# Piece 3 read last: a new order of input loads and of VectorE's layer-norm work in a fused attention and mixture-of-experts kernel

## The chip, the cores and the metric

The kernel runs on all eight cores of one Trainium2 chip. Each core works on its own tokens and no core waits for another. The metric is the device time of one execution in microseconds, which is that of the slowest core. Two runs of the kernel before the change took 46.45 and 48.3 us (median 47.38 us). A third execution was profiled: it took 46.34 us, and its slowest core, core 7, spans 44.6 us from the first to the last instruction. Times inside the profile count from the start of that span.

## The reference, cut to what matters

The input is `x`, 4 sequences of 1024 tokens with 128 channels. It goes through two residual steps.

```python
h = jnp.tanh(layernorm(x) @ W1.T + b1_)           # xn = layernorm(x)
s = h @ W2.T + b2_
e = jnp.exp(s - max_over_the_sequence(s))
x = x + cumsum(e * xn) / cumsum(e)                # running weighted mean along the sequence
xf = layernorm(x)
logits = l2norm(xf) @ l2norm(gate_w).T            # 16 experts, the best 8 by sigmoid, weights normalized
y = sum over the experts of weight * (silu(xf @ w_gate) * (xf @ w_up)) @ w_down
x = x + y + (silu(xf @ sw_gate) * (xf @ sw_up)) @ sw_down
```

The first layer norm needs, for each token, the mean and the variance over its 128 channels. The reading that concerns the change is that step and what follows it up to the scores `s`.

## The kernel before, in words

Core 2b + h gives the output of half h of sequence b, 512 tokens. For the attention step it needs the scores of the whole sequence, so it loads all 1024 tokens, as four **pieces** of two tiles (a tile is 128 tokens by 128 channels): pieces 0 and 1 are the other half's tokens, pieces 2 and 3 its own. A piece is one load of 128 KB, `x0` to `x3`. `W1` is 64 KB (`w1t`).

The program is written out by hand, engine by engine; each engine runs its list in order, and semaphores tie the lists together. No scheduler reorders anything. Around the change the lists are these.

- **SyncE's queue (SP)** issues x0, x2, W1, then waits until x0 has landed and issues the expert weights `gate_up` (two loads, `gu`), `down_w` and a table. **ScalarE's queue** issues x1, x3, four columns of constants and `gate_w`.
- **VectorE (DVE)** does for each piece `spread1(k)` (one batch-norm-statistics instruction over the two tiles, L401) and `plus_eps1(k)` (variance plus epsilon, L406). `shift(k)` (L411) prepares a bias for ScalarE; `scaled(t)` (L424) writes the normalized tile `xn[t]` for tiles 0, 2, 3, 4, 6 and 7. `turned(1)` (L444) copies the transposed piece 1 out of PSUM. Later on `high_part` (L469) rounds the first half of `gate_up`.
- **GpSimd (POOL)** turns each piece's variance into 1/sqrt (`rstd`, L343), in the order 0, 1, 2, 3. `shift(k)` and the `scaled` of a piece wait for it.
- **ScalarE (ACT)** normalizes tiles 1 and 5 (L232), copies the transposed pieces 0, 2 and 3 (L237) and takes the tanh (L241).
- **TensorE (PE)** starts with 12 matmuls on constants (`keep_warm`, L650), then transposes pieces 0 and 1 (`turn_xn`, L659), multiplies piece 0 by W1 (`hidden(0)`, L667), transposes piece 2, `hidden(1)`, transposes piece 3, `score(0)` (L673), `hidden(2)`, `score(1)`, `hidden(3)`, and goes on to the maximum of the scores (`top`, L680). Behind that come the weighted sums, the second layer norm, the routing and the experts, with the residual stored by two queues at the end.

The tile numbers matter for what follows: piece k holds tiles 2k and 2k + 1.

Of the kernel before, what the change touches and what calls it, by code (L numbers as in the profile page):

```python
# [11 lines left out]
PIECES = 4  # L12
# [28 lines left out]
def attention_moe_kernel(nc: bass.Bass, x, small, gate_w, pair_select, gate_up, down_w, out):  # L41
# [8 lines left out]
    with ctx:  # L50
        def sb(name, shape, dt=f32):
            return ctx.enter_context(nc.sbuf_tensor(name, shape, dt))
# [42 lines left out]
        xin = sb("xin", [P, 2 * TILES, D])  # L95
# [87 lines left out]
        x_loaded = [ctx.enter_context(nc.semaphore(f"x_loaded{k}")) for k in range(PIECES)]  # L183
# [3 lines left out]
        def piece(k):  # L187
            return slice(k * PW, (k + 1) * PW)
# [4 lines left out]
        def tiles_of(k):  # L193
            return slice(k * PIECE_TILES, (k + 1) * PIECE_TILES)
# [7 lines left out]

        @block.sync
        def _(sp):
            for k in range(0, PIECES, 2):
                sp.dma_start(xin[:, tiles_of(k), :].rearrange("p t d -> p (t d)"), x[k]).then_inc(x_loaded[k], 16)
            sp.dma_start(w1t[:], small[:, C_W1:C_W1 + P]).then_inc(s["w1_in"], 16)
            half = PAIRS * CHUNK_W // 2
            sp.wait_ge(x_loaded[0], 16)
            sp.dma_start(gu[:, 0:half], gate_up[:, 0:half]).then_inc(s["gu_in_a"], 16)  # L210
            sp.dma_start(gu[:, half:GU], gate_up[:, half:GU]).then_inc(s["gu_in_b"], 16)
            sp.dma_start(dn[:], down_w).then_inc(s["dn_in"], 16)
            sp.wait_ge(s["select_zero"], 1)
            sp.dma_start(select_f[0:2 * E, :], pair_select).then_inc(s["select_in"], 16)
            sp.wait_ge(s["result_dve"], 1)
            sp.dma_start(out[:, piece(1)], result_t[:, piece(1)]).then_inc(s["stored"], 16)
            sp.wait_ge(s["stored"], 32)

        @block.scalar
        def _(act):  # L220

            for k in range(1, PIECES, 2):
                act.dma_start(xin[:, tiles_of(k), :].rearrange("p t d -> p (t d)"), x[k]).then_inc(x_loaded[k], 16)
            act.dma_start(columns[:], small[:, C_COLUMNS:C_ALL]).then_inc(s["columns_in"], 16)
            act.dma_start(gw[:], gate_w).then_inc(s["gate_w_in"], 16)
# [167 lines left out]
        def _(dve):  # L393
# [5 lines left out]
            def spread_of(src, bn, k, done):  # L399

                nc.vector.bn_stats(bn[:, tiles_of(k), :].rearrange("p t s -> p (t s)"),  # L401
                                   src[:, tiles_of(k), :].rearrange("p t d -> p d t")).then_inc(s[done], 1)

            def plus_eps(bn, var_eps, k, done, ready):
                dve.wait_ge(s[done], k + 1)
                nc.vector.tensor_scalar(var_eps[:, tiles_of(k)], bn[:, tiles_of(k), SQUARES], 1.0 / D, EPS, ALU.mult,  # L406
                                        ALU.add).then_inc(s[ready], 1)

            def shift(k):
                dve.wait_ge(s["rstd1_set"], k + 1)  # L410
                nc.vector.scalar_tensor_tensor(out=shift1[:, tiles_of(k)], in0=bn1[:, tiles_of(k), MEAN], scalar=-1.0,  # L411
                                               in1=rstd1[:, tiles_of(k)], op0=ALU.mult,
                                               op1=ALU.mult).then_inc(s["shift1_set"], 1)

            def spread1(k):
                dve.wait_ge(x_loaded[k], 16)
                spread_of(xin, bn1, k, "spread1_set")

            def plus_eps1(k):
                plus_eps(bn1, var_eps1, k, "spread1_set", "stats1_set")  # L420

            def scaled(t):
                dve.wait_ge(s["rstd1_set"], t // PIECE_TILES + 1)
                nc.vector.tensor_scalar(xn[:, t, :], xin[:, t, :], bn1[:, t, MEAN:MEAN + 1], rstd1[:, t:t + 1],  # L424
                                        ALU.subtract, ALU.mult).then_inc(s["xn_dve"], 1)
# [2 lines left out]
            plus_eps1(0)  # L428
            spread1(1)
            plus_eps1(1)  # L430
            spread1(2)
            shift(0)
            scaled(0)
            plus_eps1(2)
            scaled(2)
            scaled(3)
            spread1(3)
            plus_eps1(3)
            shift(2)
            scaled(4)  # L440

            def turned(k):
                dve.wait_ge(s["xnt_ps"], k + 1)
                nc.vector.tensor_copy(xnt[:, piece(k)], ps_xnt[k][:, 0:PW]).then_inc(s["xnt_dve"], 1)  # L444

            turned(1)
            scaled(6)
            scaled(7)

# [506 lines left out]
```

## Time and profile before

| | core 7 | core 4 |
|---|---|---|
| span, us | 44.6 | 43.8 |
| first statistics (x0 has landed), us | 3.86 | 3.35 |
| tile 6 normalized from, us | 8.12 | 7.61 |
| last VectorE copy (`result_t`), us | 41.97 | 41.21 |

The profiled execution's own time is 46.34 us, 1.74 us over the span of its slowest core. Over that span PE is busy 39.9 us (89%), DVE 28.7 (64%), POOL 27.2 (61%) and ACT 23.4 (53%). Those shares are means over stages with different limits: the tail, from the scores to the end, is dense work on PE, and the first ten microseconds are a relay between four engines. A core's span depends on when x0 lands, so two cores are put side by side above: core 7 is the slowest, core 4 one of the two fastest.

In the timeline a row gives the start, the duration, the engine, the line and the tensors of an instruction (or of several alike, with x and their count), and in brackets how long the engine was idle before and what ended it. An instruction on DVE may start some hundredths of a microsecond before its predecessor's recorded end.

### The profile page before, as it was taken

To read this page: it belongs to the slowest core of one execution; us is meant where nothing else is said; L and a number is where in the kernel's file an instruction comes from. 1 tells how busy PE (TensorE), PEld (TensorE's weight loads), DVE (VectorE), ACT (ScalarE), POOL (GpSimd) and SP (SyncE) were. 2 spreads that over 40 slices of the span, in tenths; PEclk is the share of its full clock that TensorE was granted. 3 is DMA by queue.
4 is the path that set the end of the run, shared out by engine and by line. 5 is a ranking of instruction groups with operands and counts; after the bars stand their busy time and mean duration, and the time that the engine had idled before them with its cause. 6 is when DMAs were issued, how large, how long until landed. Compare 5 with 4: busy or idle time off the path is not lost.

```text
span 44.6 us, 746 instructions; the slowest of 8 cores (43.8 to 44.6 us)
## 1 busy us (share of the span) xinstructions
PE 39.9 (89%) x232; PEld 31.2 (70%) x232; DVE 28.7 (64%) x105; ACT 23.4 (53%) x49; POOL 27.2 (61%) x36
## 2 busy tenths in 40 slices
PE   0999997999999999959999999999999999999600
PEld 0333455697885997719998787867888889899400
DVE  2105989732947669995349999899941966397300
ACT  0057047756606999533929389177903939324300
POOL 3920894640500796779700089999999999992000
PEclk9999999999999999999999999999999999999999
DMA  0298487998961000000000000000000000000042
GB/s 0 24 297 177 52 88 162 237 198 296 399 207 50 0 15 7 0 0 0 0 0 0 0 0 0 0 0 0 0 0 0 0 0 0 15 0 0 0 166 69
DMA packets 1667, 2.74 MB, mean 61 GB/s; under 512 B 336, under 2 KB 1248, under 8 KB 1664
## 3 DMA queue, kind: packets, MB, share of 16 engines
q1 hardware_dynamic: 1056, 2.29, 20.6%
q10 hardware_dynamic: 608, 0.40, 3.0%
q8 instruction: 2, 0.03, 0.4%
q14 instruction: 1, 0.01, 0.1%
HBM read 2.44 MB, written 0.26 MB: 61 GB/s over the span
## 4 chain that ended last, share of the span: by engine, by line
PE 87%; ACT 2%; DVE 2%; issue 1%
PE bank L650 13%; PE bank L782 10%; PE bank L786 9%; PE bank L783 9%; PE bank L667 5%; PE bank L856 5%; PE bank L830 4%; PE bank L853 4%; PE bank L852 4%; PE bank L673 4%; PE bank L754 2%; PE bank L659 2%; PE bank L733 2%; PE bank L728 2%; PE bank L718 2%; PE bank L680 2%
## 5 line engine op out<-in xcount | busy, mean ns | idle before, releaser
L389 POOL TENSOR_TENSOR h_lo<-hfull,h_hi 128x512 fp32r<-128x512 f32 x7 | 8.8, 1291 | 0.1
L354 POOL TENSOR_TENSOR gu_lo<-gu,gu_hi 128x256 fp32r<-128x256 f32 (+1 forms) x9 | 6.1, 703 | 4.0 <-DVE xw L485 2.4
L782 PE MATMUL bank<-xft_hi,gu_hi 128*128 128x512 f32 (+1 forms) x20 | 7.5, 378 | 0.6 <-ACT xft_hi L288 0.6
L650 PE MATMUL bank<-warm 128*128 128x512 bf16 x16 | 6.7, 568 | 1.2 <-DVE warm L395 1.2
L783 PE MATMUL bank<-xft_hi,gu_lo 128*128 128x512 f32 (+1 forms) x20 | 7.2, 361 | 0.0
L786 PE MATMUL bank<-xft_lo,gu_hi 128*128 128x512 f32 (+1 forms) x20 | 7.0, 364 | 0.0
L294 ACT ACTIVATE silu<-bank 128x512 f32<-128x512 f32 x8 | 4.7, 594 | 3.1 <-PE bank L786 3.0
L573 DVE TENSOR_TENSOR hfull<-prod,bank 128x512 f32<-128x512 f32 x7 | 4.7, 683 | 2.2 <-PE bank L830 2.2
L298 ACT CAST h_hi<-hfull 128x512 fp32r<-128x512 f32 x7 | 4.2, 618 | 2.0 <-DVE hfull L573 1.9
L377 POOL TENSOR_TENSOR dn_lo<-dn,dn_hi 128x640 fp32r<-128x640 f32 (+1 forms) x2 | 2.8, 1430 | 3.7 <-DVE comb_hl L613 3.7
L568 DVE TENSOR_TENSOR prod<-silu,bank 128x512 f32<-128x512 f32 x7 | 4.8, 686 | 0.1
L650 PEld LDWEIGHTS bank<-warm 128*128 128x128 bf16 x16 | 2.0, 133 | 3.9 <-issue 2.8
L782 PEld LDWEIGHTS bank<-xft_hi,gu_hi 128*128 128x128 f32 x20 | 3.8, 188 | 1.1 <-issue 0.8
L343 POOL TENSOR_TENSOR rstd<-var_eps,minus_half 128x2 f32<-128x2 f32 x4 | 2.8, 728 | 2.7 <-DVE var_eps L406 2.7
L852 PE MATMUL bank<-h_hi,dn_hi 128*128 128x256 f32 x16 | 4.2, 278 | 0.0
L853 PE MATMUL bank<-h_hi,dn_lo 128*128 128x256 f32 x16 | 4.2, 278 | 0.0
L783 PEld LDWEIGHTS bank<-xft_hi,gu_lo 128*128 128x128 f32 x20 | 3.8, 189 | 0.4
L786 PEld LDWEIGHTS bank<-xft_lo,gu_hi 128*128 128x128 f32 x20 | 3.6, 188 | 0.6
L856 PE MATMUL bank<-h_lo,dn_hi 128*128 128x256 f32 x16 | 3.6, 284 | 0.0
L401 DVE BATCH_NORM_STATS2 bn<-xin 128x6 f32<-128x256 f32 x4 | 1.7, 426 | 2.6 <-DMA xin<-x 2.6
L852 PEld LDWEIGHTS bank<-h_hi,dn_hi 128*128 128x128 f32 x16 | 3.0, 188 | 0.1
L853 PEld LDWEIGHTS bank<-h_hi,dn_lo 128*128 128x128 f32 x16 | 3.0, 188 | 0.1
(125 smaller groups left out, 85.5 us busy)
## 6 DMA issues: line engine op xcount, KB each, us to landing
gu<-gate_up SPq DMA_DIRECT2D x1, 576.0 KB, 8.3
dn<-down_w SPq DMA_DIRECT2D x1, 576.0 KB, 9.8
gu<-gate_up SPq DMA_DIRECT2D x1, 512.0 KB, 7.2
xin<-x ACTq DMA_DIRECT2D x2, 128.0 KB, 3.5
xin<-x SPq DMA_DIRECT2D x2, 128.0 KB, 3.0
select_f<-pair_select SPq DMA_DIRECT2D x1, 128.0 KB, 9.6
out_t<-result_t ACTq DMA_DIRECT2D x1, 128.0 KB, 1.8
out_t<-result_t SPq DMA_DIRECT2D x1, 128.0 KB, 1.8
```

Of the source, the lines that this page charges most:

```text
L294: nc.scalar.activation(silu[c][:], ps_gate[c % 2][:], ACT.Silu).then_inc(s["silu_set"], 1)
L354: nc.gpsimd.tensor_tensor(gu_lo[:, cols], gu[:, cols], word(gu_hi[:, cols]), ALU.subtract).then_inc(s["gu_lo_set"], 1)
L389: nc.gpsimd.tensor_tensor(h_lo[c][:], hfull[c][:], word(h_hi[c][:]), ALU.subtract).then_inc(s["h_lo_pool"], 1)
L568: nc.vector.tensor_tensor(prod[c][:], silu[c][:], ps_up[c % 2][:], ALU.mult).then_inc(s["prod_set"], 1)
L573: nc.vector.tensor_tensor(hfull[c][:], prod[c][:], ps_comb[c % 2][:], ALU.mult).then_inc(s["hfull_set"], 1)
L650: mm(bank[free][:], warm[:], warm[:].unsqueeze(1).broadcast_to([P, TILES, P]), start=True, stop=True)
L782: mm(out_[:, tokens], gu_hi[:, cols], xft_hi[:, tokens], start=True, stop=False)
L783: mm(out_[:, tokens], gu_lo[:, cols], xft_hi[:, tokens], start=False, stop=False)
L786: return mm(out_[:, tokens], gu_hi[:, first:first + P], xft_lo[:, tokens], start=False, stop=True)
L852: mm(ps_y[p][:, 0:PW], dn_hi[:, cols], h_hi[c][:, piece(p)], start=False, stop=False)
L853: mm(ps_y[p][:, 0:PW], dn_lo[:, cols], h_hi[c][:, piece(p)], start=False, stop=False)
L856: return mm(ps_y[p][:, 0:PW], dn_hi[:, c * D:(c + 1) * D], h_lo[c][:, piece(p)], start=False, stop=c == LAST)
```

## The change

Two lists change. In the queues W1 takes the second place on SP and x3 the third, and x2 takes the second place on ScalarE's queue. On VectorE the statistics of piece 2 stand behind `scaled(0)`, and the statistics of piece 3 and their `plus_eps1` stand behind `turned(1)`, directly ahead of `scaled(6)`.

```diff
         def _(sp):
-            for k in range(0, PIECES, 2):
-                sp.dma_start(xin[:, tiles_of(k), :].rearrange("p t d -> p (t d)"), x[k]).then_inc(x_loaded[k], 16)
+            sp.dma_start(xin[:, tiles_of(0), :].rearrange("p t d -> p (t d)"), x[0]).then_inc(x_loaded[0], 16)
             sp.dma_start(w1t[:], small[:, C_W1:C_W1 + P]).then_inc(s["w1_in"], 16)
+            sp.dma_start(xin[:, tiles_of(3), :].rearrange("p t d -> p (t d)"), x[3]).then_inc(x_loaded[3], 16)
             half = PAIRS * CHUNK_W // 2
             sp.wait_ge(x_loaded[0], 16)
...
-            for k in range(1, PIECES, 2):
+            for k in (1, 2):
                 act.dma_start(xin[:, tiles_of(k), :].rearrange("p t d -> p (t d)"), x[k]).then_inc(x_loaded[k], 16)
...
             plus_eps1(1)
-            spread1(2)
             shift(0)
             scaled(0)
+            spread1(2)
             plus_eps1(2)
             scaled(2)
             scaled(3)
-            spread1(3)
-            plus_eps1(3)
             shift(2)
             scaled(4)
...
             turned(1)
+            spread1(3)
+            plus_eps1(3)
             scaled(6)
             scaled(7)
```

On VectorE, from the statistics of piece 2 to the normalizing of tiles 6 and 7, the list was this before; the first `BN_STATS` row is piece 2's, the second piece 3's, `bn1<-xin` means statistics from the input, and the `x2` rows are tiles 2 and 3, then tiles 6 and 7.

```order
L401 BN_STATS bn1<-xin 128x6
L411 SCALAR_TENSOR_TENSOR shift1<-bn1,rstd1 128x2
L424 TENSOR_SCALAR xn<-xin,bn1,rstd1 128x128
L406 TENSOR_SCALAR var_eps1<-bn1 128x2
L424 TENSOR_SCALAR xn<-xin,bn1,rstd1 128x128 x2
L401 BN_STATS bn1<-xin 128x6
L406 TENSOR_SCALAR var_eps1<-bn1 128x2
L411 SCALAR_TENSOR_TENSOR shift1<-bn1,rstd1 128x2
L424 TENSOR_SCALAR xn<-xin,bn1,rstd1 128x128
L444 COPY xnt<-bank01 128x256
L424 TENSOR_SCALAR xn<-xin,bn1,rstd1 128x128 x2
```

In the changed kernel the same stretch of VectorE's list reads so.

```order
L411 SCALAR_TENSOR_TENSOR shift1<-bn1,rstd1 128x2
L424 TENSOR_SCALAR xn<-xin,bn1,rstd1 128x128
L401 BN_STATS bn1<-xin 128x6
L406 TENSOR_SCALAR var_eps1<-bn1 128x2
L424 TENSOR_SCALAR xn<-xin,bn1,rstd1 128x128 x2
L411 SCALAR_TENSOR_TENSOR shift1<-bn1,rstd1 128x2
L424 TENSOR_SCALAR xn<-xin,bn1,rstd1 128x128
L442 COPY xnt<-bank01 128x256
L401 BN_STATS bn1<-xin 128x6
L406 TENSOR_SCALAR var_eps1<-bn1 128x2
L424 TENSOR_SCALAR xn<-xin,bn1,rstd1 128x128 x2
```

Piece 2's statistics have moved down two places, to behind tile 0, and piece 3's pair of instructions down three places, to behind tile 4 and the copy of piece 1. The instructions are the same 87 in number; PE, ACT's compute and POOL keep their lists.

## Rows read from the trace of the kernel before

**Rows 1.** Cores: span and mean granted TensorE clock of two cores.

```profile
core 4: 43.8 us, clock 1.000
core 7: 44.6 us, clock 0.999
```

**Rows 2.** Chain that ended last, core 4: start, duration, what; from piece 3's statistics.

```profile
6.16 0.35 DVE bn L401
6.78 0.80 POOL rstd L343
7.61 0.53 DVE xn L424
8.19 0.44 PE bank L659 x2
```

**Rows 3.** Timeline of DVE, core 7, first statistics to tiles 6 and 7.

```profile
3.86 0.43 DVE L401 BATCH_NORM_STATS2 bn<-xin 128x6 f32<-128x256 f32 x1 [2.61 <-DMA xin<-x]
4.33 0.17 DVE L406 TENSOR_SCALAR var_eps<-bn 128x2 f32<-128x2 f32 x1
...
5.39 0.16 DVE L411 SCALAR_TENSOR_TENSOR shift<-bn,rstd 128x2 f32<-128x2 f32 x1
5.47 0.34 DVE L424 TENSOR_SCALAR xn<-xin,bn,rstd 128x128 f32<-128x128 f32 x1
5.73 0.16 DVE L406 TENSOR_SCALAR var_eps<-bn 128x2 f32<-128x2 f32 x1
6.07 0.60 DVE L424 TENSOR_SCALAR xn<-xin,bn,rstd 128x128 f32<-128x128 f32 x2 [0.18 <-POOL rstd L343]
6.59 0.42 DVE L401 BATCH_NORM_STATS2 bn<-xin 128x6 f32<-128x256 f32 x1
7.04 0.17 DVE L406 TENSOR_SCALAR var_eps<-bn 128x2 f32<-128x2 f32 x1
7.12 0.15 DVE L411 SCALAR_TENSOR_TENSOR shift<-bn,rstd 128x2 f32<-128x2 f32 x1
...
7.45 0.41 DVE L444 COPY xnt<-bank 128x256 f32<-128x256 f32 x1
8.12 0.60 DVE L424 TENSOR_SCALAR xn<-xin,bn,rstd 128x128 f32<-128x128 f32 x2 [0.26 <-POOL rstd L343]
```

**Rows 4.** Timeline of POOL, core 7: `rstd` of pieces 0 to 2.

```profile
4.65 2.06 POOL L343 TENSOR_TENSOR rstd<-var_eps,minus_half 128x2 f32<-128x2 f32 x3 [2.13 <-DVE var_eps L406]
```

**Rows 5.** Timeline of PE, core 7: `hidden(1)` and, behind piece 3's transposes, `score(0)`.

```profile
8.16 0.60 PE L667 MATMUL bank<-xnt,w1t 128*128 128x256 f32 x2
...
8.97 0.56 PE L673 MATMUL bank<-neg_w,hid 128*128 128x64 f32 x4
```

**Rows 6.** Timeline of DVE, core 4: tiles 6 and 7, and the last copy.

```profile
7.61 0.60 DVE L424 TENSOR_SCALAR xn<-xin,bn,rstd 128x128 f32<-128x128 f32 x2 [0.26 <-POOL rstd L343]
41.21 0.42 DVE L641 COPY result_t<-bank 128x256 f32<-128x256 f32 x1 [0.91 <-PE bank L856]
```

**Rows 7.** Timeline of DVE, core 7: the wait for `gate_up`, and the last copy.

```profile
11.09 0.43 DVE L469 CAST gu_hi<-gu 128x512 fp32r<-128x512 f32 x1 [0.42 <-DMA gu<-gate_up]
...
41.97 0.42 DVE L641 COPY result_t<-bank 128x256 f32<-128x256 f32 x1 [0.93 <-PE bank L856]
```

**Rows 8.** Transfers, core 7: issues by line, KB each, median us from issue to landing.

```profile
xin<-x ACTq DMA_DIRECT2D x2, 128.0 KB, 3.5
...
w1t<-small SPq DMA_DIRECT2D x1, 64.0 KB, 4.2
```

**Rows 9.** Timeline of SyncE's queue, core 7: when W1 is issued.

```profile
1.71 0.42 SPq L207 DMA_DIRECT2D w1t<-small  x1
```

**Rows 10.** Timeline of DVE, core 6: piece 2's statistics wait for x2.

```profile
5.45 0.43 DVE L401 BATCH_NORM_STATS2 bn<-xin 128x6 f32<-128x256 f32 x1 [0.87 <-DMA xin<-x]
```

**Rows 11.** Chain that ended last, core 7: constant matmuls, and one of the expert stage.

```profile
1.15 5.30 PE bank L650 x12
...
23.57 0.23 PE bank L782
```

## The prediction

> **What bounds the kernel now.** I read the spans of the cores first, then the chain of waits on a fast and on the slowest core, then the timeline of the first ten microseconds engine by engine. The spans go from 43.8 us (core 4) to 44.6 (core 7) [rows 1], so one core sets the time, but all do the same work and their order shows in any of them. On core 4 the chain up to the scores is a plain relay [rows 2]: VectorE does the statistics of piece 3 (6.16), then comes POOL's `rstd` for piece 3 (6.78), then VectorE's tiles 6 and 7 (7.61), and PE's transposes of piece 3 (8.19). From there on the chain is PE almost without a break. So the front of the kernel ends when piece 3 is normalized, and whatever delays piece 3's statistics delays everything behind.
>
> Core 7 is the same relay 0.51 us later: its tiles 6 and 7 start at 8.12 against 7.61 [rows 2, 3]. There the chain of waits runs through PE's constant matmuls, which end late, but this is a tie: `hidden(1)` begins at 8.16 and lasts 0.60, so it ends at 8.76, and tile 7 is ready at 8.12 + 0.60 = 8.72 [rows 3, 5]. `score(0)` and the rest wait behind the transposes in PE's list.
>
> How stiff is the tail? From the start of tile 6 to the last copy core 4 takes 41.21 - 7.61 = 33.60 us [rows 6], core 7 takes 41.97 - 8.12 = 33.85 [rows 3, 7]. The 0.25 between them has a visible cause, VectorE's wait of 0.42 for `gate_up` on core 7 [rows 7], ahead of the score work that shares its list. So a delay of tile 6 arrives at the end one for one, less up to 0.25 on core 7, where a later start hides the wait for `gate_up`.
>
> **The change part by part.** Nothing is added or removed; I move the instructions on core 7's timeline with the steps that its own rows show.
>
> 1. *Piece 2's statistics behind tile 0.* Before, they ran while VectorE waited for the first `rstd` anyway: `shift(0)` starts at 5.39, and POOL, which started at 4.65 and takes 2.06 for three, is through with the first at about 5.34 [rows 3, 4]. Moved, they lose that cover: `shift(0)` stays at 5.39 and tile 0 at 5.47; the next instruction starts 0.26 after a tile (5.47 to 5.73), so the statistics start at 5.73, and `plus_eps1(2)` 0.45 later (6.59 to 7.04), at 6.18; tiles 2 and 3 from 6.18 + 0.08 = 6.26 instead of 6.07 [rows 3].
> 2. *Shift and tile 4.* From a `plus_eps1` to the first VectorE instruction that uses the `rstd` it takes 1.06 (4.33 to 5.39) to 1.08 (7.04 to 8.12), POOL included [rows 3]. So `shift(2)` comes at 6.18 + 1.07 = 7.25 instead of 7.12, tile 4 at 7.32, and the copy of piece 1 at 7.32 + 0.26 = 7.58 instead of 7.45. Tile 5 on ScalarE waits for the same shift, so piece 2 is late by about the same 0.13. That costs nothing by itself, since PE waits later for piece 3.
> 3. *Piece 3's statistics behind the copy.* The step from the copy to the next instruction has no row, because VectorE then idled. Below it is the copy's 0.41 less the 0.08 by which other instructions overlap, 0.33; above, the whole 0.41 [rows 3]. I take 0.34, since the tile (0.34 long, the next 0.26 after its start) is its nearest neighbour and overlaps. The statistics then start at 7.92, where they started at 6.59; `plus_eps1(3)` at 8.37; tile 6 at 8.37 + 1.07 = 9.44 instead of 8.12. With the bounds of this step and the 1.06 to 1.08 above, tile 6 comes between 9.42 and 9.53, which is **1.30 to 1.41 later; I take the 1.32 of the steps**. The Trainium skill, page "VectorE: DVE Perf Modes", section "The DRAIN you can't avoid", says that after every operation the next one waits until the pipeline has emptied. By that rule the step would be the full 0.41 and the delay 1.39; the rows with overlaps of 0.08 speak for the smaller one, and the forecast moves by less than 0.1 between them.
> 4. *PE.* Between the end of `hidden(1)` and tile 7 (now 9.44 + 0.60 = 10.04) PE has nothing that its list lets it run: `score(0)` is ready but stands behind the transposes. All of it, `hidden(2)`, `score(1)`, `hidden(3)` and the maximum, moves by the same 1.32, as before it began 0.25 after tile 7 [rows 3, 5].
> 5. *The loads.* x2 takes x3's former second place on ScalarE's queue. The two loads there take 3.5 us in the median and are issued before 1.71, when SP is at its third [rows 8, 9]; that puts x2 before 5.2 on core 7, and it is needed at 5.73: no cost. x3 takes W1's third place on SP, issued at 1.71 and landing 4.2 later, 5.9 [rows 8, 9]; twice as many bytes may add some, but it is needed at 7.92 only. W1 early helps nobody: `hidden(0)` waits for a transposed piece. The issue of `gate_up` waits for x0 and has as many issues ahead of it as before.
>
> **Sum.** On core 7, 1.32 less the 0.25 of the hidden `gate_up` wait is 1.07: 44.6 + 1.07 = 45.67 us of span. Core 4 would come to 43.8 + 1.32 = 45.12, so core 7 stays the slowest. Against the profiled execution's own time, 46.34, this makes 47.41; against the lower of the two runs shown (46.45) 47.52. I predict **47.5 us**. The median shown, 47.38, lies 1.04 above the profiled time only because its two runs are 46.45 and 48.3; 47.5 is meant for a run like the profiled one. A difference of 2% is 0.93 us here, about what a measurement of this kernel can tell from no change.
>
> **The rivals.**
>
> - *The late weights hide more (within 2%).* The gain at `gate_up` was 0.25 on core 7. Where the slowest core of the usual execution loses 0.4 or more by it, the net delay falls under 0.93. For it: core 7 did wait 0.42 [rows 7]. Against it: only part of that 0.42 reached the end. At a gain of 0.5 the time is 46.34 + 1.32 - 0.5 = 47.2. Together with smaller steps than mine, chance 0.14.
> - *The move frees piece 1 (no change).* The copy of piece 1 no longer stands behind piece 3's statistics, and if it came 0.45 earlier, `hidden(1)` could as well. Against it: step 2 has the copy later, not earlier, and PE would then only wait longer for piece 3. It would give 46.4. Chance 0.04.
> - *x2 was what made the slow cores slow (faster).* On core 6 VectorE sat 0.87 waiting for x2, with tile 0, which was ready, behind it in the list [rows 10]. The changed list does tile 0 first. For it: that wait is real, and it may be larger in other executions. Against it: core 6 was not the slowest, and the moved statistics of piece 3 cost 1.32 there too. It decides only from an x2 that costs 2.3 us on SP (1.32 + 0.93 = 2.25) and not on ScalarE's queue; the time would then be some 45.4. Chance 0.04.
> - *PE's clock falls (much slower).* The new idle time on PE, from about 8.9 to tile 6's arrival (9.44 + 0.34), comes in a stretch of small matmuls. The mean granted clock is 0.999 on core 7 [rows 1], yet its constant matmuls at the start took 5.30 / 12 = 0.44 us each for 512 columns, the pace of the lower of TensorE's two levels (1.2 and 2.4 GHz), and those of the expert stage 0.23 [rows 11]. If the lower pace came back for as long as those 5.3 us, half of that, 2.6, would be lost: 46.34 + 1.07 + 2.6 = 50.0. The Trainium skill, page "TensorE: Matmul & The Clock Gate", section "What's actually happening", puts it that "the default state is throttled, and activity releases the throttle", which is the rule that this rival rests on. Against it: the idle time is under 1 us. Chance 0.03.
> - *x3 lands later than 7.9.* Then its lateness adds to 1.32. It has 2 us of slack [rows 8, 9]. Chance 0.03, at perhaps 48.
>
> **How the numbers follow.** My forecast has what is left, 0.72, with 47.3 to 47.8 as its own range (net delays of 0.95 to 1.32 on either base). Its low edge and the first rival touch 2%, so some of its chance, 0.05, goes to "within 2%", and 0.03 of the first rival goes to "slower". Slower by over 2%: 0.67 + 0.03 + 0.03 + 0.03 = 0.76. Within 2%: 0.05 + 0.11 + 0.04 = 0.20. Faster: 0.04. The range goes down to 47.0, which takes in the first rival, and up to 48.3, which takes in a late x3 or a median that, as in the runs shown, stands above the undisturbed value; the faster case, the unchanged one and the clock are left out.
>
> **What would show it.** In the profile of the changed kernel: VectorE's piece 3 statistics start about 4.06 after the first ones (now 2.73); tile 6 starts 5.58 after them (now 4.26); the wait before it is still `rstd`; PE is idle ahead of piece 3's transposes for 0.8 to 1.1 us; the wait for `gate_up` is gone on every core; from tile 6 to the last copy it takes 33.60 on every core. The forecast is wrong if the last copy's distance from tile 6 shrinks under 33.6 on cores that did not wait for `gate_up`, if tile 6 is less than 5.3 after the first statistics, or if x3 or x2 is what VectorE waits for.

## The result, and the profile after

The changed kernel takes 47.69 us (median of 11 runs, 47.37 to 47.9), the kernel before on the same chips 46.41 (median of 10, 46.23 to 48.3). The ratio is **1.027, 95% interval 1.023 to 1.031**: slower by 1.28 us between the medians. The 48.3 is an execution in a slower state of the chip; the ratio leaves such runs out, here and below.

The profiled execution of the changed kernel took 47.2 us; its cores span 45.0 to 45.4 us, against 43.8 to 44.6. Core 4 is put beside core 4 of before, since x0 landed at nearly the same time in both; where [rows 3] of core 7 stand for before, the distances on core 4 are the same within 0.01. The timeline of VectorE on core 4 of the changed kernel, in the columns of [rows 3]:

```profile
3.37 0.43 DVE L401 BATCH_NORM_STATS2 bn<-xin 128x6 f32<-128x256 f32 x1 [2.12 <-DMA xin<-x]
...
4.90 0.16 DVE L411 SCALAR_TENSOR_TENSOR shift<-bn,rstd 128x2 f32<-128x2 f32 x1 [0.36 <-POOL rstd L343]
...
5.24 0.43 DVE L401 BATCH_NORM_STATS2 bn<-xin 128x6 f32<-128x256 f32 x1
5.70 0.17 DVE L406 TENSOR_SCALAR var_eps<-bn 128x2 f32<-128x2 f32 x1
5.78 0.60 DVE L424 TENSOR_SCALAR xn<-xin,bn,rstd 128x128 f32<-128x128 f32 x2
6.70 0.16 DVE L411 SCALAR_TENSOR_TENSOR shift<-bn,rstd 128x2 f32<-128x2 f32 x1 [0.33 <-POOL rstd L343]
6.78 0.34 DVE L424 TENSOR_SCALAR xn<-xin,bn,rstd 128x128 f32<-128x128 f32 x1
7.04 0.42 DVE L442 COPY xnt<-bank 128x256 f32<-128x256 f32 x1
7.37 0.42 DVE L401 BATCH_NORM_STATS2 bn<-xin 128x6 f32<-128x256 f32 x1
7.83 0.17 DVE L406 TENSOR_SCALAR var_eps<-bn 128x2 f32<-128x2 f32 x1
8.81 0.60 DVE L424 TENSOR_SCALAR xn<-xin,bn,rstd 128x128 f32<-128x128 f32 x2 [0.81 <-POOL rstd L343]
...
42.40 0.42 DVE L641 COPY result_t<-bank 128x256 f32<-128x256 f32 x1 [0.92 <-PE bank L856]
```

Count from the first statistics, so that the landing of x0 drops out. Piece 3's statistics start at 7.37 - 3.37 = 4.00 (before 6.59 - 3.86 = 2.73 [rows 3]), tile 6 at 8.81 - 3.37 = 5.44 (before 8.12 - 3.86 = 4.26 [rows 3]). Tile 6 is late by 1.18. VectorE now waits for POOL in three places: 0.36 and 0.33 us where before it had the statistics of pieces 2 and 3 to do, and 0.81 ahead of tile 6, where it waited 0.26 [rows 3], since a shift, tile 4 and the copy filled the rest. From tile 6 to the last copy (the tail) it takes 42.40 - 8.81 = 33.59; it was 33.60 [rows 6].

On six cores tile 6 starts 5.43 to 5.44 after the first statistics; on cores 3 and 6 it is 5.61, since the copy of piece 1 came 0.17 later there. The tail is 33.57 to 33.60 on all eight.

The timeline of PE on the same core shows where the delay arrives, with the rows that answer to [rows 5]:

```profile
7.62 0.60 PE L667 MATMUL bank<-xnt,w1t 128*128 128x256 f32 x2
9.38 0.44 PE L659 MATMUL bank<-ident,xn 128*128 128x128 f32 x2 [1.17 <-DVE xn L424]
9.65 0.56 PE L673 MATMUL bank<-neg_w,hid 128*128 128x64 f32 x4
10.05 0.65 PE L667 MATMUL bank<-xnt,w1t 128*128 128x256 f32 x2
```

PE idles 1.17 us for tile 6 on this core and four others, and 1.00, 0.86 and 0.73 on cores 7, 3 and 6, whose constants end late (6.43 to 6.46). `score(0)`, behind the transposes in PE's list, begins at 9.65, 0.24 after tile 7 (8.81 + 0.60 = 9.41), as before.

The chain that ended last, section 4 of the page (on core 2, the slowest), has taken in the relay of the front:

```profile
PE 70%; DVE 9%; DMA 6%; POOL 5%; issue 2%; ACT 1%; POOLq 0%
```

Before, on core 7, PE had 87% of the chain and DVE 2%, because PE's constant matmuls and the relay were nearly tied there. Now the relay is later than the constants on the slowest core.

### The profile page after: what moved, and what is told of

It is laid out like the page before. It is cut to its first block, busy times and chain, and to the rows that moved or that the text cites. A ratio compares the mean times of both kernels' runs of the same rounds, so it can differ in the third digit from the quotient of the medians.

```text
span 45.4 us, 746 instructions; the slowest of 8 cores (45.0 to 45.4 us)
## 1 busy us (share of the span) xinstructions
PE 39.0 (86%) x232; PEld 30.6 (67%) x232; DVE 28.5 (63%) x105; ACT 23.6 (52%) x49; POOL 27.1 (60%) x36
## 4 chain that ended last, share of the span: by engine, by line
PE 70%; DVE 9%; DMA 6%; POOL 5%; issue 2%; ACT 1%; POOLq 0%
PE bank L782 10%; PE bank L786 9%; PE bank L783 9%; DMA xin<-x 6%; POOL rstd L343 5%; PE bank L856 4%; PE bank L830 4%; PE bank L852 4%; PE bank L853 4%; PE bank L673 4%; DVE bn L401 3%; PE bank L754 2%; DVE xn L424 2%; PE bank L733 2%; PE bank L667 2%; PE bank L728 2%
## 5 line engine op out<-in xcount | busy, mean ns | idle before, releaser
L650 PE MATMUL bank<-warm 128*128 128x512 bf16 x16 | 5.5, 481 | 1.2 <-DVE warm L395 1.2
L659 PE MATMUL bank<-ident,xn 128*128 128x128 f32 x8 | 2.1, 318 | 1.8 <-DVE xn L424 1.8
L659 PEld LDWEIGHTS bank<-ident,xn 128*128 128x128 f32 x8 | 1.1, 138 | 3.5 <-DVE xn L424 2.3
```

The lines of the kernel that those rows point to most:

```text
L650: mm(bank[free][:], warm[:], warm[:].unsqueeze(1).broadcast_to([P, TILES, P]), start=True, stop=True)
```

## The experiments

All start from the kernel before, and each changes only what its diff shows. Where a run has a ratio, it is to the kernel before.

**The loads alone.**

```diff
-            for k in range(0, PIECES, 2):
-                sp.dma_start(xin[:, tiles_of(k), :]...
+            sp.dma_start(xin[:, tiles_of(0), :]...
             sp.dma_start(w1t[:], small[:, C_W1:C_W1 + P])...
+            sp.dma_start(xin[:, tiles_of(3), :]...
...
-            for k in range(1, PIECES, 2):
+            for k in (1, 2):
```

> The loads in the new order, VectorE's list as before. Theory (VectorE's order carries the whole cost): tile 6 starts 4.26 us after the first statistics as before, except on cores where x3 lands too late. The changed kernel's trace has x3 landing 3.9 to 5.2 us after its issue at about 1.7, so between 5.6 and 6.9, while this list wants it 2.73 us after the first statistics, at 6.0 to 6.6: some cores wait up to 0.8 us for x3. Time 46.4 to 46.9 us, at most 1% over before. Rival (the loads carry the cost): tile 6 late by 0.8 us or more on every core, 47.4 us or more.

Ratio 1.003 (0.999 to 1.007), median 46.49 us: no difference that can be measured. But the new order is not free by itself. On core 6 of this run x3 is late for VectorE's old place, in its timeline:

```profile
3.45 0.43 DVE L401 BATCH_NORM_STATS2 bn<-xin 128x6 f32<-128x256 f32 x1 [2.20 <-DMA xin<-x]
...
6.50 0.43 DVE L401 BATCH_NORM_STATS2 bn<-xin 128x6 f32<-128x256 f32 x1 [0.24 <-DMA xin<-x]
```

Piece 3's statistics start 3.05 after the first ones instead of 2.73, and tile 6 0.34 later. On cores 1, 4 and 7 they start at 2.93 to 2.96, on the other four at 2.71 to 2.72. So half the cores pay 0.2 to 0.35 us at tile 6 for x3's third place, far from the 1.2 us of the change.

**VectorE's list alone.**

```diff
-            spread1(2)
             shift(0)
             scaled(0)
+            spread1(2)
...
-            spread1(3)
-            plus_eps1(3)
...
             turned(1)
+            spread1(3)
+            plus_eps1(3)
```

> VectorE's new list, the loads as before. Theory: the whole cost. Tile 6 starts 5.43 us after the first statistics (before 4.26, changed kernel 5.43), 33.58 us from tile 6 to the last copy, time 47.6 us, 2.5% over before. Rival (the loads carry the cost): 46.4 to 46.9 us, tile 6 at 4.3 to 4.8.

Ratio 1.024 (1.016 to 1.031), median 47.27 us. Tile 6 starts 5.43 to 5.44 after the first statistics on six cores, 5.50 on core 7 and 5.65 on core 1 (piece 2's statistics are 0.20 late there, and tile 6 by as much); the tail is 33.57 to 33.60 on all eight. This is the changed kernel's loss, without the new loads.

**Piece 2's move alone, and piece 3's alone.** The first takes the upper half of that diff, the second the lower.

> Only piece 2's statistics move behind tile 0; piece 3's statistics and the loads stay as before. Theory: piece 3's statistics start 0.19 us later (2.92 instead of 2.73 after the first ones), tile 6 at 4.45, time 46.6 us, 0.4% over before. Rival (piece 2's move is the main cost, since it holds up rstd of piece 2 and with it tile 4 and PE): 0.6 us or more.

> Only piece 3's statistics move behind the copy of piece 1; piece 2's statistics and the loads stay as before. Theory: the second shift waits for the third rstd (2.89 after the first statistics), the copy at 3.23, piece 3's statistics at 3.56, tile 6 at 4.99 to 5.1, so 0.73 to 0.83 us late; time 47.2 us, 1.6 to 1.8% over before. Rival (this move alone is the whole cost): tile 6 at 5.43, 47.6 us.

Piece 2's move: ratio 1.004 (1.000 to 1.007), median 46.39 us; piece 3's statistics at 2.91 to 2.92 and tile 6 at 4.45 on every core, 0.19 late, as expected. Piece 3's move: ratio 1.017 (1.010 to 1.024), median 47.16 us; tile 6 at 4.99 to 5.06 on six cores. On cores 0 and 6 it is 5.37 and 5.42, for another reason that the timeline of core 0 names:

```profile
7.27 0.42 DVE L442 COPY xnt<-bank 128x256 f32<-128x256 f32 x1 [0.30 <-PE bank L659]
7.62 0.42 DVE L401 BATCH_NORM_STATS2 bn<-xin 128x6 f32<-128x256 f32 x1
```

The copy waits for PE's transposes of piece 1. On these cores the constants end late, at 6.46, and the four transposes of pieces 0 and 1 behind them take 0.98 and 0.80 us; on cores 2 and 7, whose constants end as late, they take 0.66 and 0.68, and the copy is 0.06 late or not at all. Piece 3's statistics wait behind a copy that they don't need. In the changed kernel piece 2's move had already made the copy later (3.66 to 3.67 after the first statistics on six cores, 3.83 on cores 3 and 6), so that this second wait costs 0.17 on two cores instead of about 0.4.

On the cores without that second wait the moves together cost 1.17, apart 0.19 and 0.73, which is 0.25 less. With piece 2's move alone, POOL's later `rstd` of piece 2 is covered by piece 3's statistics, which still stand ahead of the shift. With piece 3's move alone, that `rstd` comes at its old time. With both, the shift waits for it in the open, the 0.33 in the timeline above.

**Piece 3's statistics ahead of the copy.** As VectorE's list alone, but with `turned(1)` behind `plus_eps1(3)`.

> VectorE's new list with the loads as before, but piece 3's statistics directly ahead of the copy of piece 1 instead of behind it. Theory: the place of the statistics alone sets the delay, so they start 3.66 us after the first ones instead of 4.00. What it also tells apart is why the step from plus_eps1(3) to tile 6 shrank from 1.08 (before) to 0.97 us (changed kernel): if POOL's rstd is slower while VectorE works beside it, that step is 1.07 again here, where the copy runs beside rstd, and tile 6 comes at 5.19; if not, 0.97 and 5.09. Time 47.3 us, 2.0% over before.

Ratio 1.013 (1.005 to 1.022), from three runs of 46.89 to 47.43 us. On seven cores tile 6 is at 5.10 to 5.11, 0.33 earlier than in the changed list: the copy's place is worth its own 0.33. Core 7 shows something else:

```profile
6.24 0.43 DVE L401 BATCH_NORM_STATS2 bn<-xin 128x6 f32<-128x256 f32 x1 [1.07 <-DMA xin<-x]
...
9.48 0.60 DVE L424 TENSOR_SCALAR xn<-xin,bn,rstd 128x128 f32<-128x128 f32 x2 [0.49 <-POOL rstd L343]
```

Here x2 landed late on SP, its old place. Piece 2's statistics start 3.02 after the first ones instead of 1.87, 1.15 late, and tile 6 is at 6.26 instead of 5.11: all of the 1.15 is passed on. In the kernel before, on core 6 [rows 10], piece 2's statistics were 0.96 late (2.04 against 1.08) and tile 6 only 0.56 (4.82 against 4.26). The old list had slack there. The new order has none, and core 1 of the run of VectorE's list alone says the same with 0.20.

**The opposite move: piece 3's statistics ahead of tiles 2 and 3.**

```diff
             plus_eps1(2)
+            spread1(3)
+            plus_eps1(3)
             scaled(2)
             scaled(3)
-            spread1(3)
-            plus_eps1(3)
```

> The opposite move: piece 3's statistics and plus_eps1 go ahead of tiles 2 and 3, directly behind plus_eps1(2); piece 2's statistics and the loads stay as before. Theory (what delays piece 3's statistics delays the end): POOL is then the next in the relay, rstd of piece 3 ends about 3.55 us after the first statistics, tile 6 comes at 3.6 to 3.9 instead of 4.26, and PE, which is busy with hidden(1) until then, gains 0.2 to 0.3 us on cores whose constant matmuls end early and nothing on the others. Time 46.1 to 46.4 us, 0 to 0.7% below before. Rival (PE's list is the bound in the kernel before): no change.

A miss: ratio 1.006 (1.001 to 1.011), median 46.78 us. Tile 6 does come early, at 3.83 to 3.90 on four cores, but other waits take its place. The timeline of VectorE on core 7:

```profile
11.03 0.43 DVE L469 CAST gu_hi<-gu 128x512 fp32r<-128x512 f32 x1 [1.06 <-DMA gu<-gate_up]
```

The wait for `gate_up` has grown from 0.42 [rows 7] to 1.06 and makes the tail 34.55 instead of 33.85. On cores 1, 5 and 6 PE's constants last to about 6.45 us, the copy of piece 1 waits for the transposes behind them (0.24 to 0.47), and the tails are 34.06 to 34.11; on core 3 VectorE waits 0.80 for x2. So tile 6 sets the end only as long as nothing else is later: in this profile, what is gained there is lost to the weights, the constants or x2.

**The same with 11 constants instead of 12** (`WARM_START = 11`).

> As the early statistics of piece 3, and 11 constant matmuls at the start instead of 12. Theory: on cores where the constants end late (6.45 us) PE is free 0.4 us earlier, so the gain of the early statistics is seen on every core: 46.0 to 46.2 us, 0.5 to 0.9% below before. Rival (TensorE reaches the higher pace later with fewer constants): the durations of the first transposes and of the products with W1 grow, and the time is 46.4 us or more.

No difference: ratio 1.000 (0.995 to 1.005). The gain that I expected is not there in the time, which is that of the slowest core: in the runs that enter the ratio the median span over all cores is 43.9 us against 44.1 before, but that of the slowest core is 44.6 against 44.55. In the profile other waits stand in its place again: on core 3 0.51 us for `gate_up` (tail 34.05), on core 2 0.26 for x2 and 0.29 for x3 (tile 6 at 4.47), on core 0 0.24 for the transposes of piece 1.

**What made POOL's step shorter.** Two runs ask why the step from `plus_eps1(3)` to tile 6 fell from 1.08 to 0.98, which is where a term of the forecast was off. In the first, piece 2's statistics stand behind tile 0, as in the change, and piece 3's directly ahead of tile 4; in the second only ScalarE's list changes.

```diff
-            spread1(2)
             shift(0)
             scaled(0)
+            spread1(2)
...
+            shift(2)
             spread1(3)
             plus_eps1(3)
-            shift(2)
             scaled(4)
```

> VectorE's list with the loads as before: piece 2's statistics behind tile 0, and piece 3's statistics and plus_eps1 directly ahead of tile 4, so that POOL's rstd of piece 3 runs beside tile 4 (SBUF to SBUF) and then the copy out of PSUM. If it is work like tile 4 that makes rstd slow, the step from plus_eps1(3) to tile 6 is 1.07 us again and POOL's rstd 0.79; if rstd is slow for another reason, the step is 0.97 and rstd 0.70, as it was beside the copy alone. Tile 6 then at 4.9 us after the first statistics, time 47.0 us.

```diff
             turned(0)
-            scaled(5)
...
             hidden_of(0)
+            scaled(5)
```

> The kernel before with one move on ScalarE alone: tile 5 is normalized behind the first tanh instead of ahead of it, so that ScalarE does nothing beside POOL's rstd of piece 3. It asks why that rstd takes 0.79 us in the kernel before and 0.69 to 0.72 elsewhere. If ScalarE's tile 5 beside it is the cause, rstd takes 0.70 here and tile 6 starts 4.16 us after the first statistics; if VectorE's tile 4 and copy beside it are, 0.79 and 4.26 as before. The move itself holds PE's transposes of piece 2 back by about 0.9 us, so the time is 46.9 to 47.4 us either way.

The rows of POOL for piece 3's `rstd` on core 4, first of the changed kernel:

```profile
8.08 0.70 POOL L343 TENSOR_TENSOR rstd<-var_eps,minus_half 128x2 f32<-128x2 f32 x1 [1.41 <-DVE var_eps L406]
```

with piece 3's statistics ahead of the copy:

```profile
7.79 0.70 POOL L343 TENSOR_TENSOR rstd<-var_eps,minus_half 128x2 f32<-128x2 f32 x1 [1.08 <-DVE var_eps L406]
```

with tile 4 and the copy beside `rstd`:

```profile
7.69 0.72 POOL L343 TENSOR_TENSOR rstd<-var_eps,minus_half 128x2 f32<-128x2 f32 x1 [0.82 <-DVE var_eps L406]
```

and with ScalarE's tile 5 moved away:

```profile
6.86 0.79 POOL L343 TENSOR_TENSOR rstd<-var_eps,minus_half 128x2 f32<-128x2 f32 x1 [0.52 <-DVE var_eps L406]
```

With ScalarE's tile out of the way `rstd` is still 0.79 and tile 6 at 4.26, so that tile is not the cause (47.24 us, one run). The copy beside it leaves 0.70, and tile 4 with the copy 0.72, tile 6 at 4.86 to 4.88 (46.81 us, one run). Of what was varied, VectorE's tile 4 in the alignment of the kernel before is left: there it starts 0.10 ahead of `rstd`, as it does here with ScalarE's tile moved away, and 0.17 ahead of it in the run that gave 0.72. That this shift of 0.07 is what makes `rstd` 0.07 longer was not isolated, and the cause **stays open**.

**The wait for the weights moved back**, in the kernel before and, in a second run, together with the early statistics.

```diff
             low_of(0)
+            bias_of(0)
             dve.wait_ge(s["gu_in_a"], 16)
             high_part(0)
-            bias_of(0)
-            high_part(1)
             dve.wait_ge(s["weight_set"], 1)
             low_of(1)
+            high_part(1)
             bias_of(1)
```

> The kernel before with one move elsewhere: VectorE's wait for the first half of gate_up and its two roundings go behind bias_of(0) and low_of(1), so that a late gate_up no longer stands ahead of the maximum of the scores. Theory (from tile 6 to the end the kernel is stiff but for this wait): 33.60 us from tile 6 to the last copy on every core, also where gate_up is late; time 46.1 to 46.4 us, 0 to 0.6% below before. Rival (the wait only moves to the next use): tails of 33.75 or more stay on cores with late weights, no change.

> Early statistics of piece 3 and the later wait for gate_up together. Theory: what took the gain of the early statistics away was the wait for gate_up, 1.06 us on core 7 there, and a late x2 on core 3. With the wait moved, tile 6 at 3.84 on cores whose constants end early and the longest tail under 34.2; time 46.0 to 46.4 us, 0.2 to 0.9% below before. Rival (late loads simply stop it one instruction later): 46.6 us or more.

Alone: ratio 0.995 (0.991 to 0.999), median 46.39 us, the first version below the kernel before, by 0.5%, and only just told apart from it. The tail is 33.57 to 33.64 on seven cores; on core 7 it is 34.03, behind constants that end late. No core of that profile waited for `gate_up`, so the profile does not show the late case. The second run does, on core 3:

```profile
11.25 0.43 DVE L469 CAST gu_hi<-gu 128x512 fp32r<-128x512 f32 x1 [0.37 <-DMA gu<-gate_up]
...
41.05 0.42 DVE L640 COPY result_t<-bank 128x256 f32<-128x256 f32 x1 [0.92 <-PE bank L855]
```

A wait of 0.37 leaves a tail of 33.71 (tile 6 at 7.34), against 33.62 to 33.67 on the cores of this profile without a wait and with early constants; 0.42 made it 33.85 before [rows 7]. With both moves the ratio is 0.994 (0.988 to 1.0005), from only four of its twelve runs. In the profile six cores span 43.5 to 43.7 us, but cores 4 and 6 take 44.2, where the constants end late. Beyond the wait for the weights, the early statistics show no gain that these runs can tell.

## Why the prediction was right, and where a step was off

**The mechanism and the sign** held: piece 3's statistics end the front, and their place on VectorE's list sets the end. VectorE's list alone gives 1.024 and puts tile 6 where the changed kernel has it; the loads alone give 1.003.

**Step 1** (piece 2's statistics) held: 1.87 after the first ones, as forecast (5.73 - 3.86), and tiles 2 and 3 at 2.41 (forecast 2.40).

**Steps 2 and 3** were mis-sized in one term, POOL's. I took 1.07 from `plus_eps1` to the first user of `rstd`, from the two rows at hand, 1.06 and 1.08; it is 1.00 for piece 2 (5.70 to 6.70) and 0.98 for piece 3 (7.83 to 8.81). That is 0.07 + 0.09 = 0.16 too much, and 0.02 came back elsewhere: tile 6 was forecast 5.58 after the first statistics (9.44 - 3.86) and is at 5.44, a delay of 1.18 instead of 1.32, outside the bounds of 1.30 to 1.41 (the lower one, added up again with 1.06 in both places, is 1.29). The two rows were long for different reasons. The 1.06 is POOL's first `rstd`, which starts 0.32 after its `plus_eps1` (4.33 to 4.65 [rows 3, 4]; after the change still 1.06, 3.84 to 4.90), where the later ones start after 0.25 (5.70 to 5.95, 7.83 to 8.08). The 1.08 holds the one `rstd` of 0.79. The others take 2.06 / 3 = 0.69 [rows 4], 0.10 less, and 1.08 - 0.10 is the 0.98 measured.

The term without a row, from the copy to the next instruction, held: 0.33 (7.04 to 7.37), 0.34 forecast. The Trainium skill, page "VectorE: DVE Perf Modes", section "The DRAIN you can't avoid", says that the next operation does not start until the pipe is empty, and adds that one which is not held starts earlier. The prediction used the first half alone, as its upper case; here the next instruction began 0.09 before the copy's recorded end (0.33 after its start, with 0.42 recorded), which agrees with the second half.

**Step 4** held: one for one, tail 33.57 to 33.60 on all cores. PE's idle time is 0.73 to 1.17, where 0.8 to 1.1 was forecast. What the prediction says of the tail before is right for `gate_up` but not complete. On cores 3, 5 and 7 of before the waits for `gate_up` are 0.17, 0.32 and 0.42 and the tails 33.60, 33.75 and 33.85, so a wait beyond some 0.17 reached the end. But core 2 had a tail of 33.74 without such a wait: its constants lasted to 6.46, and `score(0)` began 0.38 after tile 7 instead of 0.25. The later tile 6 hides this too: 33.57 after. That is 0.03 under the 33.6 that the prediction named as a sign of being wrong, but the cores of before with neither delay already had 33.58 to 33.61.

**Step 5** held in the changed kernel, where no core's VectorE shows a wait for a load of x but x0. Its margin was wrong: I gave x3 2 us of slack by W1's 4.2 us. In the run of the loads alone x3 took 4.5 to 4.9 us from issue to landing on the four cores that were late, and in the changed kernel up to 5.2 (core 3: issued at 1.71, landed at 6.9, wanted at 7.6). That left 0.7 of slack, which the changed list has because it wants piece 3 so late.

**The sum.** Over all cores and runs the median span is 45.3 us after; before it is 44.15, in the runs that enter the ratios of the first four experiments. The difference is 1.15, close to the delay of tile 6. I forecast 1.07 for the slowest core, from a delay too large by 0.14 and a gain of 0.25 at `gate_up`. That wait is gone on every core, as forecast, but the usual core had none to lose; the two errors are of opposite sign, so 47.5 came near 47.69 partly by luck. Between the medians of the times the difference is 1.28, 0.13 more than between the median spans. Which core is the slowest changes from run to run. The cores with late constants, where tile 6 is late by 1.35 instead of 1.18, are a candidate for this part; it was not traced to a cause.

**The rivals.** The late weights did not hide more. Piece 1's copy came later, not earlier (3.67 against 3.59). The late x2 turned out the other way round: the new order passes it on in full, by the runs of VectorE's list alone and with the copy moved. x3 never landed later than VectorE wanted it in the changed kernel. PE's pace did not fall over the idle time: `hidden(2)` behind it takes 0.65 as before, so the rule that "the default state is throttled, and activity releases the throttle" (the Trainium skill, "TensorE: Matmul & The Clock Gate", "What's actually happening") did not come into play for this gap of 1.17 us.

## What to carry to other kernels

In a relay between engines, ask of each instruction that is moved back which wait it used to fill: statistics that ran while VectorE waited for POOL anyway cost little, and behind that wait they delayed tile 6 by 0.19 us (piece 2's), 0.73 (piece 3's) and 1.17 (both). Compare cores by distances between events (here first statistics to tile 6, and tile 6 to the end) rather than by spans; that separates the landing of a load from the change. When such a front is shortened instead, look first for what is late next, or the gain goes to a wait for weights that nobody saw.

## What was not expected of the hardware

- The same POOL instruction, `rstd` of 128x2 elements, takes 0.79 us for piece 3 in the kernel before and 0.69 to 0.72 in the changed one and in the runs with piece 3's statistics ahead of tile 4 or of the copy; moving ScalarE's tile away does not change the 0.79, and the cause is not known.
- A load's third place on SP: the 128 KB of x3, behind x0 and the 64 KB of W1, landed up to 4.9 us after its issue in the run of the loads alone and 5.2 in the changed kernel, against 4.2 for the 64 KB there before [rows 8].
